# Three tiles of the second group of rows normalised by VectorE and one by GpSimd, in place of two and two

## What was changed

GpSimd normalises only tile 7 of the second group; VectorE normalises tiles 4, 5 and 6. The semaphores are the same two, each still incremented once.

```diff
@@ -402,9 +402,8 @@
             power(lr[:, 0:4], lv[:, 0:4], 4, (ln_var, ln_rstd), 1)
             power(lr[:, 4:8], lv[:, 4:8], 4, (ln_var, ln_rstd), 2)
             pool.wait_ge(ln_rstd, 2)
-            for i in (6, 7):
-                ins = pool.tensor_scalar(h[:, i, :], x[:, i, :], mv[:, i, 0:1], lr[:, i:i + 1], ALU.subtract, ALU.mult)
-            ins.then_inc(h_pool, 1)
+            pool.tensor_scalar(h[:, 7, :], x[:, 7, :], mv[:, 7, 0:1], lr[:, 7:8], ALU.subtract,
+                               ALU.mult).then_inc(h_pool, 1)
             pool.wait_ge(h0_lo, 1)
             pool.tensor_copy(hT[:, :, :, CH:CH + PAD],
                              half_tiles(PAD)[:, :, 0:NB, CH - PAD:].bitcast(F32)).then_inc(halo_ready, 1)
@@ -845,7 +844,7 @@
             stats(0)
             stats(1)
             normalize(0)
-            normalize(1, 2)
+            normalize(1, 3)
```

## The computation

```python
def _layernorm(x, axis=-1, eps=1e-05):
    m = jnp.mean(x, axis=axis, keepdims=True)
    v = jnp.var(x, axis=axis, keepdims=True)
    return (x - m) / jnp.sqrt(v + eps)
...
    def _L0_attn_a_ref(hidden, ...):
        h = _rms(hidden, g_in)
        proj = h @ W_in.T
        # split into z, x, B, C, dt
        xt = jnp.transpose(x, (0, 2, 1))
        xc = jax.lax.conv_general_dilated(xt, conv_w, (1,), [(D_CONV - 1, 0)], feature_group_count=D_INNER, ...)
        x = jax.nn.silu(jnp.transpose(xc + conv_b[None, :, None], (0, 2, 1)))
        ...
    x = L0_attn_a_hidden                      # (4, 512, 128)
    x = x + _L0_attn_a_ref(_layernorm(x), ...)
    x = x + _L0_ffn_ref(_layernorm(x), ...)
    x = x + _L0_attn_b_ref(_layernorm(x), ...)
    x = x + _L0_ffn_ref(_layernorm(x), ...)
```

## Baseline

| | |
|---|---|
| time, median of 3 runs | 113.91 us (113.36 to 114.03) |
| the profiled execution's own time | 114.23 us |
| its span on the slowest core (core 0) | 112.5 us |
| spans of the 8 cores | 110.7 to 112.5 us |
| busy share of the span | PE 92%, PEld 82%, DVE 69%, ACT 49%, POOL 38% |

### Profiler output for the unedited kernel

The page is one execution under the profiler, slowest core; times in us unless marked ns, Lnnn a source line. Parts: engine busy times, 40 slices in busy tenths (PEclk is TensorE's granted clock), DMA queues, the critical chain, the costliest instruction groups (busy, mean ns, idle before and its releaser), DMA issues.

```text
span 112.5 us, 2293 instructions; the slowest of 8 cores (110.7 to 112.5 us)
## 1 busy us (share of the span) xinstructions
PE 103.3 (92%) x848; PEld 92.5 (82%) x848; DVE 77.4 (69%) x229; ACT 54.9 (49%) x122; POOL 42.9 (38%) x78
## 2 busy tenths in 40 slices
PE   3999699999998999999998799999999979999991
PEld 3988589999997688878976598987689877889890
DVE  0059597746897999959177698977464747598871
ACT  0344418376899979313439267750262110395500
POOL 6337865689739330096824301020313004002200
PEclk9999967999999999999999999999999999999999
DMA  1815779940000000000000000000000000000001
GB/s 45 132 69 125 129 199 318 277 178 6 3 9 0 0 0 0 6 0 0 0 6 0 0 0 6 0 0 3 0 0 0 6 0 0 0 0 0 6 0 47
DMA packets 2365, 4.41 MB, mean 39 GB/s; under 512 B 537, under 2 KB 1329, under 8 KB 2226
## 3 DMA queue, kind: packets, MB, share of 16 engines
q1 hardware_dynamic: 1904, 4.03, 14.0%
q10 hardware_dynamic: 450, 0.23, 0.9%
HBM read 4.13 MB, written 0.13 MB: 38 GB/s over the span
## 4 chain that ended last, share of the span: by engine, by line
PE 57%; DVE 20%; ACT 7%; DMA 5%; POOL 4%; issue 4%; DVEq 0%
PE convA L1207 7%; PE convB L1207 6%; DMA x<-in_x 5%; PE stateEven L1311 4%; PE turnA L1207 3%; PE stateOdd L1573 3%; PE small L1238 3%; PE convC L1207 3%; POOL lr L374 3%; PE stateOdd L1311 2%; PE convC L1479 2%; PE turnB L1207 2%; DVE xs L1073 2%; DVE bst L1010 2%; DVE xc L1085 2%
## 5 line engine op out<-in xcount | busy, mean ns | idle before, releaser
L374 POOL TENSOR_TENSOR lr<-lv,minus_half 128x1 f32<-128x1 f32 (+1 forms) x10 | 7.5, 754 | 17.8 <-DVE lv L1012 15.2
L1319 PE MATMUL stateEven<-WxT 128*128 128x256 f32 x64 | 10.1, 295 | 0.0
L508 POOL TENSOR_SCALAR xc<-xc 128x512 f32<-128x512 f32 x4 | 2.5, 616 | 19.0 <-ACT xc L720 19.0
L1319 PE MATMUL stateEven<-ident 128*128 128x128 f32 x38 | 8.0, 383 | 1.7 <-POOL ident L369 1.7
L1319 PEld LDWEIGHTS stateEven<-ident 128*128 128x128 f32 x38 | 7.2, 288 | 1.8 <-POOL ident L369 1.7
L1319 PEld LDWEIGHTS stateEven<-WxT 128*128 128x128 f32 x64 | 8.5, 193 | 0.1
L791 DVE BATCH_NORM_STATS2 bst<-x 128x6 f32<-128x128 f32 x16 | 3.5, 278 | 6.9 <-DMA x<-in_x 6.9
L1085 DVE SCALAR_TENSOR_TENSOR xc<-xc,xs 128x512 f32<-128x512 f32 (+1 forms) x10 | 6.0, 619 | 0.8
L1573 PE MATMUL stateOdd<-wdn,xc 128*128 128x128 f32 x32 | 5.3, 294 | 0.2 <-DVE xc L1085 0.2
L485 POOL TENSOR_TENSOR M<-M,Sb 128x512 f32<-128x512 f32 x2 | 2.5, 1266 | 7.3 <-DVE M L953 7.3
L1311 PE MATMUL stateEven<-xs,h 128*128 128x256 f32 (+1 forms) x16 | 4.9, 398 | 0.2 <-DVE xs L931 0.2
(11 more groups left out here) (342 smaller groups left out, 298.6 us busy)
## 6 DMA issues: line engine op xcount, KB each, us to landing
x<-in_x SPq DMA_DIRECT2D x4, 256.0 KB, 5.4
gu_raw<-in_gu SPq DMA_DIRECT2D x1, 1024.0 KB, 12.6
wzbc<-in_wzbc SPq DMA_DIRECT2D x1, 640.0 KB, 10.0
wdn<-in_dn SPq DMA_DIRECT2D x1, 512.0 KB
attw<-in_att SPq DMA_DIRECT2D x1, 256.0 KB
y<-in_wx ACTq DMA_DIRECT2D x1, 128.0 KB
y<-in_wxt SPq DMA_DIRECT2D x1, 128.0 KB
conv_bias<-in_bias SPq DMA_DIRECT2D x1, 128.0 KB
```

The source lines that it names most:

```text
L374: pool.tensor_tensor(dst, src, minus_half[:, 0:n], ALU.pow).then_inc(done[1], 1)
L1319: pe.matmul(pZ[0][:, 0:rows.shape[1]], weights, rows, start=True, stop=True)
```

## On the chip

Run time went down by 1.4%.

The changed kernel takes 112.75 us (median of 20 runs, 111.54 to 115.16) against 113.89 us before (20 runs, 113.36 to 114.43). The ratio, taken over the fast runs of each kernel (14 of the twenty after the change), is 0.9864, with a 95% interval of 0.984 to 0.9888: 1.1 to 1.6% faster. The medians of all twenty differ by 1.14 us, 1.0%.

What follows compares the result with a forecast made beforehand. The prediction took the kernel's beginning to be bound by a chain of waits through GpSimd's two tiles, not a busy engine. 113.91 less 0.82 for the chain gave 113.1, less 0.2 for the clock 112.9 us, range 111.4 to 113.6.

Steps and rivals of the forecast that it cites:

- The chain: From the second group's statistics to the first convolution: one GpSimd tile off the path, 0.83 us, turn near 12.1 instead of 12.92.
- VectorE's slack: VectorE's third tile, about 0.3 us, delays nothing, since VectorE idles 1.45 us before the second group's remainder.
- The shift reaches the end: The earlier first convolution carries through to the kernel's end: 113.91 - 0.82 = 113.1 us.
- The clock: TensorE's idle microsecond before the turn nearly vanishes, so fewer cores fall to half clock in the convolution: 0.2 us.
- a kernel without a fall: No core loses its clock anywhere in the kernel: 113.1 - 1.45 = 111.6 us.
- The later fall of core 6: Core 6 kept its clock in the convolution but fell near 60 us, losing as much; eight cores have that chance.
- a core that loses its clock twice: Earlier work makes one core fall in the convolution and near 60 us: 114.5 us; slower by over 1%: 0.07.

## Afterwards

### Why the prediction was right in the time and short in one term

The forecast was 112.9 us (111.4 to 113.6) and the kernel took 112.75, 1.4% under the kernel before by the ratio. The main cause has two halves, separated on the chip. The chain from the statistics to the first convolution became 0.77 us shorter: with that alone (the change made, but TensorE left idle 0.96 us ahead of the convolution) the kernel took 113.05 against 113.68 us, a gain of 0.63 (0.39 to 1.00 by the interval). And TensorE's idle time ahead of the second turn, after which its clock had fallen to half on many cores, went from 0.99 to 0.20 us: with that alone (the old split of tiles, six unread matmuls in the idle time) it took 113.12 us, a gain of 0.56 (0.19 to 0.94). Together that is 1.19 us where the medians show 1.14. The forecast had 0.82 for the first and 0.2 for the second, 1.02; one came out lower and the other higher, so by these medians its closeness is in part luck.

- **The chain.** The forecast took half of GpSimd's 1.66 us for two tiles off the path and put the turn 0.82 us earlier. From the second group's statistics to the turn the traces show 3.73 us for 4.51, 0.78 less, and to the convolution 5.68 for 6.44. Right. It had both engines end together, and they do, within 0.1 us (VectorE 11.86, GpSimd 11.78). The missing 0.04 us is mostly GpSimd's: its one tile took 0.86 us, so that 0.80 came off the 1.66 and not 0.83. The turn starts 0.13 to 0.14 us after GpSimd's end, as before, though the trace names VectorE as what released it.
- **VectorE's slack.** The forecast said that a third tile on VectorE moves nothing, since VectorE idles 1.45 us further on. With that tile added alone, and GpSimd's two kept, the convolution came 6.44 to 6.46 us after the statistics on seven cores, as before, and the kernel took 113.56 against 113.68 us, ratio 0.9998 (0.9975 to 1.002). Right.
- **The shift reaches the end.** The forecast carried 0.82 us whole to the end; alone it brought 0.63 us, with 0.82 inside the interval. Core by core it did arrive: over 40 executions before and 26 after, the median span of a core at full clock was 110.3 us before and 109.5 after. On cores of the profiles with neither a fall of the clock nor a late transfer, from the second group's statistics to the end the profile before has 102.6 to 102.7 us and the one after 101.5, which is 0.8 us and another 0.4 that is told of below. But the metric takes the slowest of eight, and which core that is has more causes than the chain.
- **The clock: the term that was mis-sized.** The forecast expected fewer falls in the first convolution, but gave them 0.2 us, since one of eight cores would still fall somewhere later. Measured alone it is worth 0.56 us; 0.2 is at the very edge of the interval. The falls were not moved but mostly removed: 33% of the cores over all executions of the kernel before had a mean clock below 0.99, 11% of those of the changed kernel and 10% with the old split and the idle time filled; putting 0.96 us of idle time back gave 38%. Were the cores independent, all eight would escape with a chance of 0.67 to the eighth power, 4%, before, and 0.89 to the eighth, 39%, after; counted, they escaped in 1 of 40 executions before and in 11 of 26 after. Those 11 took 112.0 us (median), not the 111.6 that the forecast had for a kernel without a fall: the next but one point says why. The later fall of core 6 in the profile before, which served as the example, is of the rarer kind. What TensorE did before the common ones is in the traces: an idle gap of 0.96 to 0.99 us, then a granted clock of 0.50 and 4.0 to 4.65 us for a convolution that takes 3.1 at 1.00, where 0.50 is 1.2 GHz and 1.00 is 2.4. By the Trainium skill, "TensorE: Matmul & The Clock Gate", section "What's actually happening", the gate follows how busy TensorE has been recently; these runs agree, as the falls came and went with the idle time (38% and 10%).
- **The rival, a core that loses its clock twice (114.5 us).** It exists, but is rare: two executions of twenty had a core with a mean clock of 0.970, twice the loss of a single fall, and took 114.6 and 115.16 us.
- **What the forecast did not see: late transfers.** In the changed kernel's profile one core at full clock took 110.4 us against 108.8 to 109.3 of five others; its ScalarE had waited 4.77 us, until 17.75, for a table of 24 KB that is issued behind two groups of `x` of 256 KB each. Before, core 3 used the table even later (18.08 us) and it cost nothing, since the half clock held the same work back: ScalarE's work of 128x96, the large dt, began 15.30 us after the convolution's start, against 13.75 to 13.79 on the three cores at full clock, and 15.28 on core 7, which also fell and had the table at 16.47. With the table issued ahead of those groups the kernel took 111.30 against 112.16 us of the changed kernel on the same chip; the ratios to the kernel before, 0.973 to 0.980 and 0.979 to 0.987, touch at their ends. Executions without any fall of the clock say the same, 111.3 against 112.0 us, so it is not the clock. The table is not the only transfer that comes late: in another execution of the changed kernel the slowest core, at full clock, took 111.0 us after ScalarE had waited 2.57 us, until 20.45, for the transfer `conv_bias` behind it. With the table first such waits ended by 18.73 us, and the table was used by 13.24. How much each of the two brought was not separated. By the Trainium skill, "DMA: Bandwidth & Descriptors", section "Queues, rings and completion order", each engine consumes the descriptors of one ring in order; the moved transfer agrees, as the table was used by 13.24 us where 17.75 had been seen.

Core 3 of the kernel before, by its timeline; its convolution started at 14.63:

```profile
18.08 0.21 ACT L570 ACTIVATE expA<-rows 128x8 f32<-128x8 f32 x1 [3.89 <-DMA rows<-in_rows]
...
29.93 0.29 ACT L590 ACTIVATE dt<-dt 128x96 f32<-128x96 f32 x1 [0.23 <-DVE dt L828]
```

Open: the undisturbed cores of the kernel before, and of the one with the old split and the idle time filled, take 96.2 us from the convolution to the end, those of the changed kernel 95.8. The 0.4 us appears at one place, near 74 us, where VectorE stands idle ahead of one instruction of an expert layer. Core 2 of the kernel before:

```profile
73.66 0.69 DVE L1073 SCALAR_TENSOR_TENSOR xs<-xs,stateEven 128x512 f32<-128x512 f32 x1 [0.40 <-issue]
```

It is not the split of tiles, as three cores with the old split and an extra tile on VectorE took 95.8 too. What the traces do show is that this idle time is there in both kernels whose VectorE has two tiles of the second group and nothing more, and in none of the six traces in which VectorE has one instruction more there. So the run with the chain alone shortened was also without it, and its 0.63 us may owe a part to that; the run with the extra tile, which was without it as well, gained nothing clear of noise (ratio 0.9975 to 1.002). Why one instruction more should matter is not known.

### What to carry to other kernels

Moving work from the engine that ends last to one that has slack is priced from the release, not from the engine's busy time; here 0.80 us of GpSimd's came off, and VectorE's third tile was free. When the wait that is shortened leaves TensorE idle, price the clock as a term of its own: count over all cores and executions how many run a stretch at half, since the slowest of eight feels even rare falls. Unread matmuls in an idle stretch of a microsecond brought half of the change's gain by themselves, and the next limit after this gain was small transfers behind large ones.

### What the runs showed of the hardware

An idle gap of 0.96 to 0.99 us, amid otherwise busy TensorE, was followed by a stretch of some 3 us at the granted clock of 0.50 on up to five of eight cores of one execution, and with the same program and gap not on the others; on one core a fall followed 0.71 us of idle time spread over 2 us, while another core of that execution kept its clock after 0.73 us. A TENSOR_SCALAR of 128x128 f32 took GpSimd 0.79 to 0.86 us and VectorE about 0.34. The table of 24 KB had its first use between 12.4 and 17.8 us on the cores of one execution, with the same program and order of issue on each.
